# Layer 0's attention scores on two 64-row tiles of TensorE, with one key tile for both heads of a pair

## The chip, the cores and the metric

The kernel runs on all eight cores of one Trainium2 chip (two dies: cores 0 to 3 and 4 to 7). The metric is the device time of one execution, in microseconds, of its slowest core. Layer 0 is computed whole on every core; in layer 1 each core owns 128 of the 1024 tokens. No core waits for another.

## What is computed

The reference is a two-layer transformer block stack on 1024 tokens of width 256. What the change touches is the attention of layer 0:

```python
xn = _layernorm(x)                               # [1024, 256]
Qr, Kr = _rope(xn @ Wq.T), _rope(xn @ Wk.T)      # 16 heads of 16
scores = einsum('bhqd,bhkd->bhqk', Qr, Kr) * DH ** -0.5
scores = where(causal, finfo.min, scores)
pattern = softmax(scores)
heads  = einsum('bhqk,bhkd->bqhd', pattern, Vh)
x = x + heads @ Wo.T + ffn0(xn)                  # ffn0: signs of the weights, relu
# layer 1: attention with semantic and geometric scores, a mixture of experts
```

## The kernel before

**Operands of a score.** A head has 16 dimensions. To keep precision with F32R operands, query and key are split into a high and a low part and stacked along the contraction: 3 x 16 rows (high by high, high by low, low by high), and 2 more rows that add minus the row's maximum (its high and low part) to the score. That is 50 rows (`STACK_ROWS`). Two heads make a pair; head 0 of the pair has its rows at partitions 0 to 49 and head 1 at partitions 64 to 113 (`STACK` = 64). The queries of both heads share one tile of 128 partitions, `q`. The keys do not: `k` is a list of two tiles, and the tile of a head holds its 50 rows and zeros everywhere else. A matmul contracts all 128 partitions of `q` with those of `k[h]`, and the zeros remove the other head.

**Buffers.** Three pairs are in flight. Pair 0 (and 3 and 6) lies in `spare`, pair 1 (4, 7) has its queries in `xT_hi[:, 0]` and its two key tiles in `xT_lo`, pair 2 (5) has its queries in `xT_hi[:, 1]` and its keys in `spare[:, 3]` and `spare[:, 4]`. GpSimd clears all of them once, since the loads write 50 rows only: `spare` at the start of the kernel (L430, semaphore `cleared` of the first block), the others at the start of the attention's block (L807 to L809, `cleared` of the second). `load_pair` (L230 to L240) issues eight DMAs for a pair on SyncE: for each head and each of q and k, 16 rows (64 KB) and 34 rows (136 KB) out of a scratch tensor in HBM. SyncE issues pair 0's loads at the end of the projection block; in the attention's block it waits for `cleared` ahead of pair 1 and again ahead of pair 2, issues both pairs' loads, then the first K weights of layer 1 (`wk_raw`), and then, for each pair p, waits for the pair's maxima, issues four small DMAs that write the two shift rows (L717), waits until all exponentials of pair p-1 have their scores, and loads pair p+2.

**Steps of TensorE.** A planner (`attention_plan`) writes one list of steps, `PE_STEPS`, and each engine runs its part of it in order:

- "max" (L839): for a block of 128 queries and up to 512 keys, the scores of both heads, queries stationary, into two PSUM banks. VectorE then takes the row maxima (L774). There are 12 such pieces for a pair, 8 of which end on the diagonal.
- "shift" (L871): transposes the maxima of the pair; ScalarE and VectorE split them in two parts, and SyncE writes them into the two spare rows of `q`.
- "exp" (L892): the same scores transposed, keys stationary, up to 512 queries, again both heads into two banks; ScalarE applies the exponential (L755). There are 12 pieces for a pair in 9 units, 8 of them on the diagonal.
- A piece on the diagonal is followed by two bf16 matmuls (L821), one for each head, that add the causal mask: the identity and the mask, 128 rows by 128 columns.
- "mix" (L911): values by probabilities, in fp32, for four heads at once, each on 32 of the array's columns (a tile of 128 rows by 32 columns). "sum" (L921) and "spread" (L931) divide by the softmax's sum.
- "down" (L861): the second half of layer 0's feed-forward. Its 16 halves are put between the steps that come before the first "exp": one behind each max step of pair 0 and of the first pieces of pair 1.

The widths of a pair's 12 max pieces are 128, 256, 384, 512 (each twice, on the diagonal) and 512 (four times, off it), and the same for its exp pieces. The first max piece of a pair waits for its eight loads (`pair_in`), its first exp piece for the shift rows (`shifted`). The order of the max steps around pairs 3 and 4 is, in `PE_STEPS` (m is max, e is exp, M is mix): `e0.8 m2.5 e1.0 m2.6 m2.7 e1.1 M ... s2 m3.0 ... e1.8 m3.2 ... s3 m4.0`.

Of the kernel before, what the change touches and what calls it, by code (L numbers as in the profile page):

```python
# [17 lines left out]
F32 = mybir.dt.float32  # L18
# [84 lines left out]
def build(nc, d):  # L103

    with ExitStack() as ctx:
# [24 lines left out]
        v_all = sb("v_all", [P, NT, H0, 2 * DH0])  # L130
        spare = sb("spare", [P, 5, T], F32R)

        q_buf = [spare[:, 0, :], xT_hi[:, 0, :], xT_hi[:, 1, :]]
        k_buf = [[spare[:, 1, :], spare[:, 2, :]], [xT_lo[:, 0, :], xT_lo[:, 1, :]], [spare[:, 3, :], spare[:, 4, :]]]
        early["wo"] = sb("wo", [P, NG, D])
        with ExitStack() as a:
            ffn = project_layer0(nc, d, a, sb, bank, x, acc, xT_hi, xT_lo, ident, ident_bf, mask_bf, v_all,
                                 spare, rope_scratch, q_buf, k_buf, early)
        heads = sb("heads", [P, NG, T])
# [93 lines left out]
def load_pair(sp, rope_scratch, pair, q, k, loaded):  # L233


    for h in range(2):
        for which, dst in (("q", q), ("k", k[h])):
            src, hi, top = rope_scratch[which][2 * pair + h], HI_ROW[which], h * STACK
            sp.dma_start(dst[top:top + DH0, :].bitcast(F32), src[hi:hi + DH0, :]).then_inc(loaded, 16)
            sp.dma_start(dst[top + DH0:top + STACK_ROWS, :].bitcast(F32), src).then_inc(loaded, 16)  # L240


def project_layer0(nc, d, ctx, sb, bank, x, room, xT_hi, xT_lo, ident, ident_bf, mask_bf, v_all, spare,
                   rope_scratch, q_buf, k_buf, early):
# [45 lines left out]
    hid_lo_done = [sem("hid_lo_by_pool"), sem("hid_lo_by_dve")]  # L290
    stored, cleared = sem("stored"), sem("cleared")

# [4 lines left out]
    with nc.Block() as block:  # L297
        @block.sync
        def _(sp):
# [26 lines left out]
            sp.wait_ge(stored, STORES * 16)  # L326
            sp.wait_ge(cleared, 1)
            load_pair(sp, rope_scratch, 0, q_buf[0], k_buf[0], early["pair_in"][0])
# [99 lines left out]
        @block.gpsimd  # L428
        def _(pool):
            nc.gpsimd.memset(spare[:].bitcast(F32), 0.0).then_inc(cleared, 1)  # L430
            pool.wait_ge(w_hi_done, 1)
            nc.gpsimd.tensor_tensor(w_lo[:], w[:], w_hi[:].bitcast(F32), ALU.subtract).then_inc(w_lo_done, 1)
            pool.wait_ge(signs_done, 2)
            nc.gpsimd.memset(v_all[:], 1.0).then_inc(v_cleared, 1)
            for m in range(4):
                pool.wait_ge(rot_hi_done, m + 1)
                nc.gpsimd.tensor_tensor(part_lo[:, m, :], rot[m % 2][:], part_hi[:, m, :].bitcast(F32),
                                        ALU.subtract).then_inc(rot_lo_done, 1)
            for n in range(0, NU, 2):
                c, u = n // UT, n % UT  # L440
                pool.wait_ge(hid_hi_done, n + 1)
                nc.gpsimd.tensor_tensor(hid_lo[c][:, u, :], hid[n % NH],
                                        hid_hi[c][:, u, :].bitcast(F32), ALU.subtract).then_inc(hid_lo_done[0], 1)
# [173 lines left out]
def attend_layer0(nc, ctx, sb, bank, ident, ident_bf, mask_bf, v_all, rope_scratch, heads, q_buf, k_buf,  # L617
# [29 lines left out]
    for n, unit in enumerate(EXP_UNITS):  # L647
# [20 lines left out]
    averaged = sem("averaged")  # L668
    cleared, down_done, down_copied, down_scaled, x_added = (
        sem(n) for n in ("cleared", "down_done", "down_copied", "down_scaled", "x_added"))  # L670

# [30 lines left out]
    with nc.Block() as block:  # L702
        @block.sync
        def _(sp):
            for pair in range(1, NB):

                sp.wait_ge(cleared, pair + 1)
                load_pair(sp, rope_scratch, pair, q_buf[pair], k_buf[pair], pair_in[pair])
# [96 lines left out]
        def _(pool):  # L805

            nc.gpsimd.memset(xT_hi[:, 0, :].bitcast(F32), 0.0).then_inc(cleared, 1)  # L807
            nc.gpsimd.memset(xT_lo[:].bitcast(F32), 0.0).then_inc(cleared, 1)
            nc.gpsimd.memset(xT_hi[:, 1, :].bitcast(F32), 0.0).then_inc(cleared, 1)  # L809
            for n in range(NT):  # L810
# [6 lines left out]
        @block.tensor  # L817
        def _(pe):
            def masked(h, out, transposed, last):
                a, b = ident_bf[:], mask_bf[:]  # L820
                done = nc.tensor.matmul(out, *((b, a) if transposed else (a, b)), start=False, stop=True)  # L821
                if last is not None:
                    done.then_inc(last, 1)

            for name, at in PE_STEPS:
                if name == "max":
# [10 lines left out]
                    for h in range(2):  # L837
                        out = bank[:, S_BANK + slot_of(p, n) + h, 0:w]
                        last = nc.tensor.matmul(out, q[:, i * P:(i + 1) * P], k[h][:, low:low + w], start=True,  # L839
                                                stop=not diagonal)  # L840
# [33 lines left out]
                elif name == "exp":  # L874
# [8 lines left out]
                    for m, (j, c) in enumerate(EXP_UNITS[n]):  # L883
# [3 lines left out]
                        for h in range(2):  # L887
                            if m == 0 and t + h >= 3:

                                pe.wait_ge(exped, t + h - 2)  # L890
                            out = bank[:, E_BANK + (t + h) % 3, col:col + end - first]
                            last = nc.tensor.matmul(out, k[h][:, j * P:(j + 1) * P], q[:, first:end], start=True,  # L892
                                                    stop=not diagonal)
                            if final and not diagonal:
# [1044 lines left out]
```

## Time and profile before

| | us |
|---|---|
| time, median of 3 runs | 497.73 (496.81 to 498.98) |
| profiled execution, span of its slowest core (core 2) | 513.9 |
| spans of the eight cores in it | 491.4, 495.0, 513.9, 513.4, 492.1, 493.5, 488.1, 493.6 |

The profiled execution's own time is that of its slowest core, 513.9 us; cores 2 and 3 stand apart from the six others (488.1 to 495.0). Core 5 is a plain one of the six, and all rows below except the first are of it.

| part of the span, core 5 | us | TensorE busy |
|---|---|---|
| layer norm, projections, rotation, feed-forward up | 0 to 59.4 | |
| waiting for pair 0's operands | 59.4 to 67.3 | 0.02 |
| max of pairs 0 and 1, feed-forward down | 67.3 to 94.3 | 26.36 |
| no step ready | 94.3 to 98.7 | 0.01 |
| attention of all pairs | 98.7 to 262.6 | |
| output projection, norm | 262.6 to 272.6 | 8.13 |
| layer 1 | 272.6 to 493.5 | 196.09 |

How it is read: TensorE's records are matmuls and weight loads. The end of a matmul is modelled, so the price of one is read from the start of it to the start of the next, not from its length. "128\*128" is rows by columns of the array that an instruction uses. A bracket behind a row is the engine's idle time before it and what ended that.

### The profile page before, as it was taken

To read this page: it belongs to the slowest core of one execution; us is meant where nothing else is said; L and a number is where in the kernel's file an instruction comes from. 1 tells how busy PE (TensorE), PEld (TensorE's weight loads), DVE (VectorE), ACT (ScalarE), POOL (GpSimd) and SP (SyncE) were. 2 spreads that over 40 slices of the span, in tenths; PEclk is the share of its full clock that TensorE was granted. 3 is DMA by queue.
4 is the path that set the end of the run, shared out by engine and by line. 5 is a ranking of instruction groups with operands and counts; after the bars stand their busy time and mean duration, and the time that the engine had idled before them with its cause. 6 is when DMAs were issued, how large, how long until landed. Compare 5 with 4: busy or idle time off the path is not lost. (4 is left out here: it accounts for less than half of the span.)

```text
span 513.9 us, 6696 instructions; the slowest of 8 cores (488.1 to 513.9 us)
## 1 busy us (share of the span) xinstructions
PE 446.4 (87%) x2576; PEld 311.9 (61%) x2576; DVE 296.6 (58%) x550; ACT 188.7 (37%) x339; POOL 77.6 (15%) x58
## 2 busy tenths in 40 slices
PE   1479669689799999999997928889999999999997
PEld 1369458566556556555565826557777677667764
DVE  4679956277366566463118799977653852412332
ACT  1435501256345555546612621532324314312111
POOL 3245654300000000000001143212101100000000
PEclk9999969889899899899999969878888888888999
DMA  7716322101011021000007812031211111400263
GB/s 206 264 41 200 134 58 94 39 0 56 21 55 45 24 62 35 38 0 3 1 1 244 262 41 84 1 123 32 72 42 41 41 42 41 155 0 0 76 212 122
DMA packets 13022, 38.63 MB, mean 75 GB/s; under 512 B 2656, under 2 KB 4576, under 8 KB 12704
## 3 DMA queue, kind: packets, MB, share of 16 engines
q1 hardware_dynamic: 12992, 38.22, 23.9%
q8 instruction: 20, 0.33, 0.3%
q14 instruction: 10, 0.08, 0.1%
HBM read 33.62 MB, written 4.59 MB: 74 GB/s over the span
## 5 line engine op out<-in xcount | busy, mean ns | idle before, releaser
L774 DVE TENSOR_REDUCE b_maxes<-bank 128x2 f32<-128x1024 f32 (+2 forms) x96 | 89.6, 956 | 53.1 <-PE bank L839 27.5
L755 ACT ACTIVATE work<-bank 128x512 f32<-128x512 f32 x140 | 76.3, 596 | 77.6 <-PE bank L821 54.6
L1709 PE MATMUL bank<-xT_hi,spare 128*128 128x512 f32 x128 | 47.0, 437 | 9.9 <-DVE work L1553 9.4
L911 PE MATMUL bank<-work,v_all 128*32 128x512 f32 (+3 forms) x372 | 39.0, 497 | 0.1
L1709 PEld LDWEIGHTS bank<-xT_hi,spare 128*128 128x128 f32 x128 | 27.2, 213 | 16.5 <-issue 10.2
L1670 POOL TENSOR_TENSOR spare<-wk_raw,spare 128x1024 fp32r<-128x1024 f32 x4 | 9.6, 2395 | 181.1 <-ACT spare L1424 181.1
L1460 ACT COPY heads<-bank 128x512 f32<-128x512 f32 x16 | 9.4, 584 | 60.2 <-PE bank L1787 60.1
L839 PE MATMUL bank<-spare 128*128 128x512 f32 (+3 forms) x72 | 21.1, 384 | 10.7 <-DMA spare<-k_stack 10.7
L1802 PE MATMUL bank<-heads,acc 128*128 128x512 f32 (+3 forms) x64 | 29.0, 605 | 0.0
L1617 DVE CUSTOM_DVE_ANT_0 work<-bank,work 128x1024 f32<-128x1024 f32 x16 | 19.6, 1222 | 15.0 <-PE bank L1778 11.8
L1743 PE MATMUL bank<-work,xqT 128*128 128x384 f32 (+1 forms) x80 | 27.8, 494 | 0.0
L1709 PE MATMUL bank<-xT_lo,spare 128*128 128x512 f32 x64 | 27.2, 426 | 0.0
L892 PE MATMUL bank<-spare 128*128 128x512 f32 (+3 forms) x72 | 23.0, 410 | 4.7 <-DMA spare<-b_shift_lo 4.7
L1787 PEld LDWEIGHTS bank<-ident,work 128*128 128x128 f32 x128 | 17.7, 158 | 12.5 <-issue 9.3
L1681 POOL TENSOR_TENSOR x<-work 128x512 f32<-128x512 f32 x8 | 10.2, 1275 | 96.1 <-DVE work L1552 78.3
L1778 PE MATMUL bank<-v_all,work 128*128 128x512 f32 x32 | 19.1, 728 | 4.7 <-DVE work L1617 2.6
L892 PE MATMUL bank<-xT_hi,xT_lo 128*128 128x512 f32 (+3 forms) x72 | 22.1, 396 | 0.4 <-ACT work L755 0.4
L839 PE MATMUL bank<-xT_lo,xT_hi 128*128 128x512 f32 (+3 forms) x72 | 21.4, 395 | 1.1 <-DMA xT_lo<-k_stack 0.8
L1787 PE MATMUL bank<-ident,work 128*128 128x128 f32 x128 | 20.1, 309 | 2.4 <-DVEq L1598 2.4
L1452 ACT ACTIVATE work<-work 128x1024 f32<-128x1024 f32 x16 | 18.4, 1149 | 9.0 <-DVE work L1617 9.0
L839 PEld LDWEIGHTS bank<-spare 128*128 128x128 f32 x72 | 12.3, 205 | 14.6 <-DMA spare<-k_stack 11.3
L1743 PEld LDWEIGHTS bank<-work,xqT 128*128 128x128 f32 x80 | 15.9, 204 | 8.2 <-issue 2.8
(196 smaller groups left out, 894.2 us busy)
## 6 DMA issues: line engine op xcount, KB each, us to landing
work<-in_gu SPq DMA_DIRECT2D x8, 768.0 KB, 5.1
work<-in_down SPq DMA_DIRECT2D x8, 384.0 KB, 3.3
wk_raw<-in_w_k SPq DMA_DIRECT2D x4, 512.0 KB, 8.6
work<-in_w_q SPq DMA_DIRECT2D x4, 512.0 KB, 7.7
work<-in_w_v SPq DMA_DIRECT2D x4, 512.0 KB, 3.6
work<-in_w_o SPq DMA_DIRECT2D x4, 512.0 KB, 3.7
spare<-k_stack SPq DMA_DIRECT2D x10, 136.0 KB
xT_hi<-q_stack SPq DMA_DIRECT2D x10, 136.0 KB
```

The costliest lines, as they stand in the source:

```text
L755: nc.scalar.activation(probs(head, n), bank[:, E_BANK + t % 3, :], ACT.Exp, scale=SCALE0).then_inc(exped, 1)
L774: nc.vector.tensor_reduce(maxes[:, p % 2, c, :, i], bank[:, first:first + 2, 0:w], AX_X, ALU.max, negate=True).then_inc(maxed, 1)
L839: last = nc.tensor.matmul(out, q[:, i * P:(i + 1) * P], k[h][:, low:low + w], start=True, stop=not diagonal)
L892: last = nc.tensor.matmul(out, k[h][:, j * P:(j + 1) * P], q[:, first:end], start=True, stop=not diagonal)
L911: last = nc.tensor.matmul(bank[32 * h:32 * h + 32, O_BANK, first - c * CH:end - c * CH], v_all[:, j, g * GH + h, :], src, start=(j == 0), ...
L1452: nc.scalar.activation(probs[:, h % NPROBS, :], probs[:, h % NPROBS, :], ACT.Exp, scale=-1.0, bias=neg_max[:, h:h + 1], accum_out=row_sum[ ...
L1617: nc.vector.tensor_tensor_reduce(probs[:, h % NPROBS, :], bank[:, S_BANK:S_BANK + NC, :] .rearrange("p b t -> p (b t)"), mask, -1.0, 3.0e3 ...
L1709: last = nc.tensor.matmul(place(step, part), a[:, k, rows], b[:, k, cols], start=(k == 0 and n == 0), stop=(k == KT - 1 and n == 2))
L1743: last = nc.tensor.matmul(place(step, part)[:, 0:w], xqT[:, k, :], l1.gu[:, m % 2, at:at + w], start=(k == 0), stop=(k == KT - 1))
L1778: last = nc.tensor.matmul(bank[:, S_BANK + c, :], q[:, h, :], keys[g % 2][:, i, c * CH:(c + 1) * CH], start=True, stop=True)
L1787: last = nc.tensor.transpose(place(step)[:, b * NQ:(b + 1) * NQ], probs[:, h % NPROBS, j * P:(j + 1) * P], ident[:])
L1802: last = nc.tensor.matmul(view[:, :, j * QPB:NQ], xn[:, j, k * P:(k + 1) * P], src, start=(j == 0), stop=(j == NT - 1))
```

## The change

Each head's matmul is given its own 50 rows of `q` and `k` in place of all 128. Both heads' keys then fit in one tile, the first head's at partitions 0 to 49, the second's at 64 to 113, as the queries already lie. Nothing has to be zero any more: the four memsets and the waits for them go. `spare` shrinks from 5 to 4 tiles, and pair 2's keys move from `spare` to `xT_lo[:, 1]`; pair 1's are in `xT_lo[:, 0]`. The masks' matmuls, the mix, the order of all steps and the number and bytes of the DMAs stay.

```diff
-        spare = sb("spare", [P, 5, T], F32R)
+        spare = sb("spare", [P, 4, T], F32R)
...
-        k_buf = [[spare[:, 1, :], spare[:, 2, :]], [xT_lo[:, 0, :], xT_lo[:, 1, :]], [spare[:, 3, :], spare[:, 4, :]]]
+        k_buf = [spare[:, 1, :], xT_lo[:, 0, :], xT_lo[:, 1, :]]
...
     for h in range(2):
-        for which, dst in (("q", q), ("k", k[h])):
+        for which, dst in (("q", q), ("k", k)):
...
             sp.wait_ge(stored, STORES * 16)
-            sp.wait_ge(cleared, 1)
             load_pair(sp, rope_scratch, 0, q_buf[0], k_buf[0], early["pair_in"][0])
...
         def _(pool):
-            nc.gpsimd.memset(spare[:].bitcast(F32), 0.0).then_inc(cleared, 1)
             pool.wait_ge(w_hi_done, 1)
...
             for pair in range(1, NB):
-
-                sp.wait_ge(cleared, pair + 1)
                 load_pair(sp, rope_scratch, pair, q_buf[pair], k_buf[pair], pair_in[pair])
...
-            nc.gpsimd.memset(xT_hi[:, 0, :].bitcast(F32), 0.0).then_inc(cleared, 1)
-            nc.gpsimd.memset(xT_lo[:].bitcast(F32), 0.0).then_inc(cleared, 1)
-            nc.gpsimd.memset(xT_hi[:, 1, :].bitcast(F32), 0.0).then_inc(cleared, 1)
...
+            def rows(h):
+                return slice(h * STACK, h * STACK + STACK_ROWS)
+
...
-                        last = nc.tensor.matmul(out, q[:, i * P:(i + 1) * P], k[h][:, low:low + w], start=True,
+                        last = nc.tensor.matmul(out, q[rows(h), i * P:(i + 1) * P], k[rows(h), low:low + w], start=True,
                                                 stop=not diagonal)
...
-                            last = nc.tensor.matmul(out, k[h][:, j * P:(j + 1) * P], q[:, first:end], start=True,
-                                                    stop=not diagonal)
+                            last = nc.tensor.matmul(out, k[rows(h), j * P:(j + 1) * P], q[rows(h), first:end],
+                                                    start=True, stop=not diagonal)
```

## Rows read from the trace of the kernel before

**Rows 1.** The page's head: span of the slowest core.

```profile
span 513.9 us, 6696 instructions; the slowest of 8 cores (488.1 to 513.9 us)
```

**Rows 2.** Spans and mean granted TensorE clock of two cores.

```profile
core 1: 495.0 us, clock 0.945
...
core 5: 493.5 us, clock 0.945
```

**Rows 3.** Core 5, stretches: length, busy us (instructions) by engine, granted clock, DMA.

```profile
core 5: us, PE busy (x) PEld busy (x) DVE busy (x) ACT busy (x) POOL busy (x), PEclk, DMA share, GB/s
143.00:146.00 3.00, 3.00 (x26) 1.84 (x26) 1.82 (x2) 1.09 (x2) 0.00 (x0) 1.00 0.13 53
97.80:104.60 6.80, 5.91 (x24) 4.63 (x25) 1.87 (x3) 2.17 (x4) 0.00 (x0) 0.50 0.00 0
94.30:98.70 4.40, 0.01 (x1) 0.04 (x1) 0.23 (x1) 1.76 (x2) 1.44 (x2) 0.89 0.09 36
98.70:115.80 17.10, 15.86 (x84) 11.27 (x84) 11.50 (x15) 9.00 (x18) 0.00 (x0) 0.83 0.00 1
...
138.00:152.70 14.70, 14.70 (x103) 7.05 (x103) 9.29 (x11) 7.39 (x14) 0.00 (x0) 1.00 0.17 57
...
216.40:262.60 46.20, 45.31 (x391) 25.81 (x395) 15.59 (x23) 23.86 (x45) 0.00 (x0) 0.96 0.01 2
```

**Rows 4.** Core 5, timeline of TensorE: start us, us, line, out<-in, shape [idle before <-releaser].

```profile
67.28 0.47 PE L839 MATMUL bank<-spare 128*128 128x128 f32 x1 [7.93 <-DMA spare<-k_stack]
...
98.69 0.76 PE L892 MATMUL bank<-spare 128*128 128x512 f32 x1 [4.42 <-DMA spare<-b_shift_lo]
...
129.92 0.69 PE L839 MATMUL bank<-spare 128*128 128x128 f32 x2 [3.30 <-DMA spare<-k_stack]
...
195.96 0.42 PE L839 MATMUL bank<-spare 128*128 128x128 f32 x2
...
216.44 0.44 PE L839 MATMUL bank<-xT_lo,xT_hi 128*128 128x128 f32 x2 [0.83 <-DMA xT_lo<-k_stack]
```

**Rows 5.** Core 5, timeline of SyncE's queue: the first load of four pairs.

```profile
69.34 0.31 SPq L239 DMA_DIRECT2D xT_hi<-q_stack  x1
...
115.80 0.33 SPq L239 DMA_DIRECT2D spare<-q_stack  x1
...
181.25 0.31 SPq L239 DMA_DIRECT2D spare<-q_stack  x1
...
201.87 0.31 SPq L239 DMA_DIRECT2D xT_hi<-q_stack  x1
```

**Rows 6.** Core 5, groups by shape: the mix; busy us, mean ns.

```profile
L911 PE MATMUL bank<-work,v_all 128*32 128x512 f32 x188 | 25.1, 603 | 0.1
```

**Rows 7.** Core 5, timeline of TensorE around 113 us: score groups between masks.

```profile
112.27 0.29 PE L821 MATMUL bank<-mask_bf,ident_bf 128*128 128x128 bf16 x2
112.37 0.59 PE L839 MATMUL bank<-spare,xT_hi 128*128 128x384 f32 x2
112.80 0.29 PE L821 MATMUL bank<-mask_bf,ident_bf 128*128 128x128 bf16 x2
...
113.45 0.29 PE L821 MATMUL bank<-ident_bf,mask_bf 128*128 128x128 bf16 x2
113.54 0.71 PE L839 MATMUL bank<-spare,xT_hi 128*128 128x512 f32 x2
114.10 0.28 PE L821 MATMUL bank<-mask_bf,ident_bf 128*128 128x128 bf16 x2
```

**Rows 8.** Core 5, timeline of TensorE around 143 us: masks, scores and a mix.

```profile
142.59 0.28 PE L821 MATMUL bank<-ident_bf,mask_bf 128*128 128x128 bf16 x2
142.68 0.42 PE L892 MATMUL bank<-xT_hi,spare 128*128 128x128 f32 x2
142.94 0.29 PE L821 MATMUL bank<-ident_bf,mask_bf 128*128 128x128 bf16 x2
...
143.81 0.28 PE L821 MATMUL bank<-mask_bf,ident_bf 128*128 128x128 bf16 x2
144.03 1.06 PE L911 MATMUL bank<-work,v_all 128*32 128x512 f32 x8
```

**Rows 9.** Core 5, GpSimd: a memset on its timeline, and its wait at the start.

```profile
67.51 1.80 POOL L808 MEMSET xT_lo<- 128x2048 f32 x1
...
POOL a_w_lo L432 <- ACT a_w_hi L335: 8.0, 1, 8.0
```

More of the change, by code:

```diff
@@ L137, in build @@
             ffn = project_layer0(nc, d, a, sb, bank, x, acc, xT_hi, xT_lo, ident, ident_bf, mask_bf, v_all,
-                                 spare, rope_scratch, q_buf, k_buf, early)
+                                 rope_scratch, q_buf, k_buf, early)
         heads = sb("heads", [P, NG, T])
@@ L240, in load_pair, with project_layer0 @@
             sp.dma_start(dst[top + DH0:top + STACK_ROWS, :].bitcast(F32), src).then_inc(loaded, 16)
-def project_layer0(nc, d, ctx, sb, bank, x, room, xT_hi, xT_lo, ident, ident_bf, mask_bf, v_all, spare,
+def project_layer0(nc, d, ctx, sb, bank, x, room, xT_hi, xT_lo, ident, ident_bf, mask_bf, v_all,
                    rope_scratch, q_buf, k_buf, early):
@@ L290, in project_layer0 @@
     hid_lo_done = [sem("hid_lo_by_pool"), sem("hid_lo_by_dve")]
-    stored, cleared = sem("stored"), sem("cleared")
+    stored = sem("stored")
     STEPS = 3
@@ L668, in attend_layer0 @@
     averaged = sem("averaged")
-    cleared, down_done, down_copied, down_scaled, x_added = (
-        sem(n) for n in ("cleared", "down_done", "down_copied", "down_scaled", "x_added"))
+    down_done, down_copied, down_scaled, x_added = (
+        sem(n) for n in ("down_done", "down_copied", "down_scaled", "x_added"))
     MAX_FORMS = [(score_chunks(i)[c][1], score_chunks(i)[c][0] + score_chunks(i)[c][1] == (i + 1) * P)
```

## Prediction

> **What bounds the kernel now.** I read the spans of the cores first [rows 1, 2]. The slowest core of the profiled execution took 513.9 us, but it sits on a die whose cores lost time late in the span, in layer 1, which the change does not touch. Core 5, of the other die, took 493.5 us, and I cost the change on core 5; a microsecond there is a microsecond of the median (497.7 us), which lies 2.7 us above the highest core of that kind (495.0).
>
> Second, busy time by stretch [rows 3]. Layer 0's attention runs from 67.3 to 262.6 us. From 138.0 to 152.7 TensorE is busy 14.70 of 14.70 us, while VectorE has 9.29 and ScalarE 7.39; from 216.4 to 262.6 it is busy 45.31 of 46.20. So TensorE is the engine that sets the pace.
>
> Third, what ended TensorE's idle time [rows 4]. It stands still at 98.69 for 4.42 us (pair 0's shift rows, by DMA), at 129.92 for 3.30 us and at 216.44 for 0.83 us, these two for the rows of pairs 3 and 7; pair 5 waits in the same way. The DMA queue's view gives the start of those loads [rows 5]: 115.80 and 201.87 us. From the first issue to the first matmul it is 14.1 and 14.6 us. Meanwhile the DMA share is 0.13, which is 2 of 16 DMA engines, at 53 GB/s [rows 3]: the tail of a load runs on two engines. Pair 6 is issued at 181.25 and its first matmul starts at 195.96, 14.7 us later and without a wait, so its slack over 14.1 is only 0.6 us [rows 4, 5]; pair 4 is alike (its window is 138.0 to 152.7). So for pairs 3 to 7 the stretch from "exponentials of pair n-3 issued" to "first matmul of pair n" is a DMA of 14.1 us, and a faster TensorE cannot shorten it beyond that slack. These five windows cover 70 of the 195 us.
>
> **Part 1: two heads on two row tiles.** There are 12 max and 12 exp pieces in each of 8 pairs, 192 groups, each two matmuls (one for each head) of the same width; together 192 groups have 73,728 columns per head. Before, the second head's matmul streams after the first's. If the two 64-row tiles run side by side, one of the two streams goes: 73,728 / 2.4 GHz = 30.7 us. No row shows two row tiles. The nearest one is the mixing step's four column tiles: 188 matmuls of 603 ns each occupy 25.1 us, 133 ns each, so about four run at once [rows 6]. I take full overlap; the other end is none (a rival below).
>
> What it costs: the masks (identity times mask, bf16, all 128 rows) stay on the full array, and 128 of the 192 groups are followed by them. The mixing step shows what a change of tiling costs. From the start of two masks to the next score matmul it is 0.09 us with no change of tiling (142.59 to 142.68), but 0.22 us to the first mix (143.81 to 144.03) [rows 8]: 0.13 more, of which 0.03 is the load of 32 weight columns at the pace of 1.2 columns per ns (a 128-column score group is bound by its loads at that pace), and 0.10 the emptying of the array. Bounds for the same between full array and row tile: 0 (nothing empties) and 0.19 (twice the column tiles' price). I take 0.10 going in, plus a weight load that can no longer be hidden, and 0.10 to 0.14 going out.
>
> By group, from mask start to mask start: before, 384 columns take 0.53 us (112.27 to 112.80), 512 take 0.65 (113.45 to 114.10), 128 take 0.35 (142.59 to 142.94) [rows 7, 8]; minus both streams (0.32, 0.43, 0.11) and the masks (0.11) that leaves 0.10 to 0.13 of overhead. After, the overhead is 0.10 + 0.107 (a 128-column load at that pace) + 0.10 to 0.14 = 0.31 to 0.35. So a masked 128-column group goes from 0.35 us to between 0.47 and 0.51, a 512-column one stays at 0.65, and only the 64 unmasked groups of 512 columns gain outright, 0.2 us each. Summed: 112 groups come in from masks or other full-array work, at 0.09 more = 10.1 us; 42 follow a mix and already pay; 38 follow another score group and pay nothing; 137 go out to full-array work, at 0.10 to 0.14 = 13.7 to 19.2. Net TensorE work: -30.7 + 10.1 + 13.7 to 19.2 = -6.9 to -1.4 us.
>
> Where it counts: outside the five windows lie the stretch from 98.7 to 115.8, the four short ones behind each window (129.9 to 138.0 is one) and the last from 216.4 on. By the order of steps they hold 36,352 columns (-15.1 us), 61 ways in (+5.5) and 71 ways out (+7.1 to +9.9): -2.5 to +0.3; I take **-1.3 us**, just on the better side of the middle, since part of a load may still hide. Inside the windows the rest of the gain turns into longer waits for pairs 3, 5 and 7, except for the 0.6 us of slack of pairs 4 and 6: **-1.2 us**.
>
> The Trainium skill, TensorE: Matmul & The Clock Gate, Part 3 (Measured speedup vs the span model), gives 3.07x for four row tiles of 32 rows, not 4x; no run here shows it. By that efficiency, 0.77, an estimate for two tiles saves only 0.35 of the 0.5, so 9 us less work would go in all, about 4.6 on the path, and the time would be 495.9 us; that is inside the rival "nothing to see" below.
>
> **Part 2: the memsets and the waits on them.** The spare tile's memset at the start goes; GpSimd's next step there waits 8.0 us for ScalarE anyway [rows 9], so it is worth 0. In the attention's block, SyncE issues pair 1's first load at 69.34, behind GpSimd's memset, which ends at 67.51 + 1.80 = 69.31; before that it stood still [rows 5, 9]. Without it the 16 loads of pairs 1 and 2 start at about 66.6. They queue on the two DMA engines, which are still busy with pair 0 to 67.2 (the first matmul's wait ends at 67.28) [rows 4], so the chain moves 2.6 us. Behind it are queued the first K weights of layer 1 and pair 0's shift rows, which release the first exponential at 98.69: that becomes 96.1. TensorE has its own work before that: it stops at 94.3 [rows 3]; its 16 groups there stand alone between full-array matmuls, lose 5,888 / 2.4 = 2.5 us and gain 14 ways in at 0.17 and 16 out at 0.12, +1.9 us, so 96.2. The first exponential moves from 98.7 to 96.2: **-2.5 us**. The DMAs themselves stay: eight per pair, of the same bytes, with pair 2's keys landing in another tile. The engines that waited behind the memsets (GpSimd's own first scaling) had been idle.
>
> **Part 3: the clock.** From 97.8 to 104.6 the granted clock is 0.50, the lower level (1.2 GHz), behind the 4.40 us in which TensorE did 0.01 us [rows 3]. With that idle time closed to near nothing the dip may vanish: 5.9 us of work would take 2.95. From 98.7 to 115.8 VectorE is busy 11.50 of 17.10, so it would let most of it pass. Bounds 0 and -2.9; other stretches with no such gap (138.0 to 152.7) show 1.00, others have a dip behind a wait as short as 0.83 us, so I take half: **-1.4 us**. The waits before pairs 3, 5 and 7 remain and grow by under 1 us, with their dips.
>
> **Sum:** -1.3 - 1.2 - 2.5 - 1.4 = -6.4 us; core 5 goes to 487.1, the median to **491.3 us** (-1.3%).
>
> **Rivals.**
> (a) Switching is cheap. At 0.06 rather than 0.10 to 0.12, 132 ways on the path give 5.3 to 7.9 us more, and the dip at 98 goes whole (1.5 more): about 482 to 484.5, and I take 484. For it: a drain may overlap with the next weight load. Against: rows 8.
> (b) Switching costs 0.19. 132 ways at 0.07 more are +9.4 outside the windows, +2.6 in windows without slack, +2.8 ahead of the first exponential: 506 us. The point from which it decides is about 0.13 us a way (the gain of 6.4 over some 190 ways that count is 0.034 above my value), so this is the mechanism that ends on the slower side, in the masked groups of 128 and 256 columns. The Trainium skill, TensorEngine Tiling, Key Properties, says that changing the tiling mode drains the engine; rows 8 agree for column tiles, with 0.13 us, and by this rule alone the change loses wherever a group is narrow.
> (c) The row tiles do not overlap, or the first head is not put on a row tile. Then 15.1 us come back outside the windows, 5.7 inside them, 2.5 ahead of the first exponential, beside the switches: 514.6 us. For it: no row shows row tiles. Against: rows 6.
> (d) Nothing to see. Overlap is partial or ways out cost the upper end and the dip stays: the first exponential's 2.5 us less what TensorE's stretches lose, 495.3 to 499.
> (e) The granted clock falls oftener, since TensorE now stands still some 0.1 us at each of 249 switches. Each further stretch of 6.8 us at 0.50 costs 3.4: two give 498, four 505.
>
> **How the numbers follow.** The forecast (-3 to -9 us) gets 0.44, (a) 0.16, (d) 0.17, (b) 0.11, (c) 0.07, (e) 0.05, evenly on both sides of the bound. 0.5%, about what a measurement of this kernel tells from no change, is 2.5 us: faster means below 495.2, slower above 500.2. Faster: 0.44 + 0.16 = 0.60. Same: 0.17 + 0.03 = 0.20. Slower: 0.11 + 0.07 + 0.02 = 0.20. The range takes in (a) from 484, the forecast, (d) and the milder half of (e), to 502; what is left out is (b), (c) and the rest.
>
> **What would show it.** The two matmuls of a group start within some 10 ns (overlap) or a stream apart (c). Mask to score rises from 0.09 to about 0.19 us. A masked 128-column group takes 0.47 to 0.51, a 512-column one 0.65. Pair 1's first load is issued near 66.6, the first exponential starts near 96.2, and the clock from 96 to 103 is 1.00 or 0.50. First issue to first matmul is still 14.1 us for pairs 3 to 7, with TensorE's waits at least as long as now. I am wrong if a group costs other than this, or if the windows are not held by the DMA.

## The result, and the profile after

| | before | after |
|---|---|---|
| time, median of 5 runs each, us | 497.79 (496.81 to 498.98) | 523.76 (520.8 to 526.97) |
| ratio of times | | 1.0511, 95% interval 1.046 to 1.0563 |

The changed kernel is 26.0 us slower; the forecast was 6.4 us faster. It lies above the range too. In some executions of any of these kernels the cores of one die show a lower granted clock than the others and the time is some per cent longer: such executions are left out of all ratios, and where too few others remain there is no interval.

The page of the profiled execution of the changed kernel, whose slowest core is core 1: the head, the line of busy times, and the granted clock in 40 slices.

```profile
span 522.0 us, 6691 instructions; the slowest of 8 cores (503.0 to 522.0 us)
...
PE 466.7 (89%) x2576; PEld 290.6 (56%) x2576; DVE 295.1 (57%) x550; ACT 188.4 (36%) x339; POOL 69.5 (13%) x54
...
PEclk9989959955559855985567999788899999999999
```

The same line of the page of the kernel before:

```profile
PEclk9999969889899899899999969878888888888999
```

The fives are new: one stands at the sixth slice, where the kernel before has a 6, four in a row from the ninth to the twelfth (104 to 157 us), and the last at the twentieth (to 261 us), where layer 0's attention ends. The view of the cores shows both dies alike, at 0.86 where [rows 2] had 0.945:

```profile
core 5: 514.0 us, clock 0.867
...
die 0 (median of its cores): 510.6 us, clock 0.868
die 1 (median of its cores): 514.8 us, clock 0.861
```

Core 5 by stretches, in the columns of [rows 3]. After the change:

```profile
97.80:104.60 6.80, 6.70 (x40) 3.39 (x40) 4.54 (x6) 4.39 (x7) 1.36 (x2) 0.83 0.00 0
98.70:115.80 17.10, 16.20 (x79) 7.74 (x75) 12.21 (x15) 9.18 (x18) 0.54 (x1) 0.61 0.00 1
100.00:260.00 160.00, 153.68 (x1080) 70.84 (x1079) 82.48 (x106) 72.71 (x140) 0.00 (x0) 0.73 0.09 27
290.00:480.00 190.00, 170.77 (x799) 124.37 (x798) 128.73 (x302) 68.73 (x124) 29.89 (x20) 0.95 0.25 82
```

Before it:

```profile
100.00:260.00 160.00, 152.20 (x1220) 92.56 (x1219) 85.01 (x110) 81.98 (x156) 0.00 (x0) 0.93 0.09 27
290.00:480.00 190.00, 170.79 (x787) 124.67 (x787) 124.11 (x281) 65.99 (x122) 27.58 (x19) 0.96 0.23 76
```

Layer 1 is as it was (0.95 against 0.96). From 100 to 260 us TensorE is as busy as before, 154 of 160 us against 152, but gets through 1080 matmuls instead of 1220. It isn't waiting longer; it works at the lower of the clock's two levels, 1.2 GHz, much of the time. The second line after the change matters most: from 98.7 to 115.8 TensorE is busy 16.20 of 17.10 us, more than the 15.86 of [rows 3], and the granted clock is 0.61 where it was 0.83. So the clock falls while TensorE has work, not behind an idle gap. The dip behind the old gap, from 97.8 to 104.6, did shrink: 0.83 where [rows 3] has 0.50.

For each run below I give the length of the attention (from the start of ScalarE's first exponential to the end of its last) and how much of it the clock's records have at the lower level, as medians of the eight cores: before 160.6 us with 17.5 at the lower level; after 185.4 with 110.9. The attention grew by 24.8 us, nearly all of the 26.0.

Now the steps of the prediction in the timeline of TensorE, core 5, in a stretch at the full clock (start, length):

```profile
140.28 0.28 PE L817 MATMUL bank<-ident_bf,mask_bf 128*128 128x128 bf16 x2
140.49 0.33 PE L888 MATMUL bank<-xT_hi,xT_lo 50*128 50x128 f32 x2
140.75 0.28 PE L817 MATMUL bank<-ident_bf,mask_bf 128*128 128x128 bf16 x2
140.97 0.50 PE L835 MATMUL bank<-spare 50*128 50x512 f32 x2
141.40 0.28 PE L817 MATMUL bank<-mask_bf,ident_bf 128*128 128x128 bf16 x2
141.61 1.06 PE L907 MATMUL bank<-work,v_all 128*32 128x512 f32 x8
```

And at the lower level, 28 us earlier:

```profile
112.55 0.40 PE L817 MATMUL bank<-ident_bf,mask_bf 128*128 128x128 bf16 x2
112.88 0.80 PE L835 MATMUL bank<-xT_lo,xT_hi 50*128 50x512 f32 x2
113.61 0.40 PE L817 MATMUL bank<-mask_bf,ident_bf 128*128 128x128 bf16 x2
```

The tile is 50\*128, so the change does what it says. The two 512-column matmuls last 0.50 us together, where they lasted 0.71 [rows 7]: the difference, 0.21, is one stream of 512 columns at 2.4 GHz. The two heads overlap fully. Mask to score takes 0.21 us (it was 0.09); a masked 128-column group takes 0.47 (140.28 to 140.75) and a 512-column one 0.65 (140.75 to 141.40). At the lower level the same 512-column group takes 1.06 us (112.55 to 113.61), so there 1 - 0.65/1.06 = 39% of the time is the clock's. The cores of this execution agree, as they differ in little but the clock: core 1 has 192.9 us of attention with 129.7 at the lower level, core 2 has 171.8 with 78.5, which is 0.41 us of attention for each microsecond at the lower level.

Last, the loads. SyncE's queue, then TensorE's first exponential step, then the view of TensorE's waits from 120 to 285 us:

```profile
68.31 0.31 SPq L239 DMA_DIRECT2D xT_hi<-q_stack  x1
```

```profile
97.68 0.51 PE L888 MATMUL bank<-spare 50*128 50x512 f32 x2 [0.57 <-ACT b_ffn_out L731]
```

```profile
PE bank L835 <- DMA xT_lo<-k_stack: 4.4, 3, 2.1
```

The first exponential waits no longer for the shift rows ([rows 4] had 4.42 us). The waits for the rows of pairs 3 to 7 are 4.4 us in three, where the kernel before has 5.4 in three (3.3, 1.3 and 0.8 us).

### The profile page after: what moved, and what is told of

The parts are those of the page before. It is cut to its first block and busy times, and to the rows that moved or that the text cites. A ratio compares the mean times of both kernels' runs of the same rounds, so it can differ in the third digit from the quotient of the medians.

```text
span 522.0 us, 6691 instructions; the slowest of 8 cores (503.0 to 522.0 us)
## 1 busy us (share of the span) xinstructions
PE 466.7 (89%) x2576; PEld 290.6 (56%) x2576; DVE 295.1 (57%) x550; ACT 188.4 (36%) x339; POOL 69.5 (13%) x54
## 5 line engine op out<-in xcount | busy, mean ns | idle before, releaser
L907 PE MATMUL bank<-work,v_all 128*32 128x512 f32 (+3 forms) x372 | 55.2, 678 | 0.4 <-DVE heads L797 0.4
L1705 PE MATMUL bank<-xT_hi,spare 128*128 128x512 f32 x128 | 44.7, 417 | 7.9 <-DVE work L1549 7.4
L888 PE MATMUL bank<-xT_hi,xT_lo 50*128 50x512 f32 (+3 forms) x120 | 34.5, 558 | 0.0
L835 PE MATMUL bank<-xT_lo,xT_hi 50*128 50x512 f32 (+3 forms) x120 | 32.7, 562 | 1.7 <-DMA xT_lo<-k_stack 1.6
L888 PEld LDWEIGHTS bank<-xT_hi,xT_lo 50*128 50x128 f32 x120 | 15.2, 242 | 26.8 <-issue 17.3
L835 PE MATMUL bank<-spare 50*128 50x512 f32 (+3 forms) x72 | 17.6, 501 | 7.9 <-DMA spare<-k_stack 7.9
L835 PEld LDWEIGHTS bank<-xT_lo,xT_hi 50*128 50x128 f32 x120 | 15.1, 258 | 16.7 <-issue 7.7
L1798 PE MATMUL bank<-heads,acc 128*128 128x512 f32 (+3 forms) x64 | 24.0, 517 | 0.0
L888 PE MATMUL bank<-spare 50*128 50x512 f32 (+3 forms) x72 | 22.0, 564 | 0.7 <-ACT b_ffn_out L731 0.6
L817 PE MATMUL bank<-ident_bf,mask_bf 128*128 128x128 bf16 x128 | 22.6, 272 | 0.0
L817 PE MATMUL bank<-mask_bf,ident_bf 128*128 128x128 bf16 x128 | 22.3, 268 | 0.0
```

Of the source, the lines that this page charges most:

```text
L835: last = nc.tensor.matmul(out, q[rows(h), i * P:(i + 1) * P], k[rows(h), low:low + w], start=True, stop=not diagonal)
L888: last = nc.tensor.matmul(out, k[rows(h), j * P:(j + 1) * P], q[rows(h), first:end], start=True, stop=not diagonal)
L907: last = nc.tensor.matmul(bank[32 * h:32 * h + 32, O_BANK, first - c * CH:end - c * CH], v_all[:, j, g * GH + h, :], src, start=(j == 0), ...
L1705: last = nc.tensor.matmul(place(step, part), a[:, k, rows], b[:, k, cols], start=(k == 0 and n == 0), stop=(k == KT - 1 and n == 2))
L1798: last = nc.tensor.matmul(view[:, :, j * QPB:NQ], xn[:, j, k * P:(k + 1) * P], src, start=(j == 0), stop=(j == NT - 1))
```

## The experiments

Two causes come into question for the lower clock. **R:** the matmuls use fewer of the array's rows, 50 at a time where it was 128. **E:** the array empties and stands still for some 0.1 us at each change between the full array and a row tile, which is what rival (e) said. The expectations call them by these letters.

**1. Masks on the row tiles.** Each head's mask is added by two matmuls of 64 rows, one on each row tile, with both heads at work in each turn. This needs the identity and the mask once more with their halves swapped (four DMAs and two copies at the start). Nothing then changes the tiling between a mask and a score.

```diff
-            def masked(h, out, transposed, last):
...
+            def masked_pair(outs, transposed, last, each):
+                ident_sw, mask_sw = early["swap"][1]
+                for turn in range(2):
+                    cols = slice(0, P)
+                    for h in range(2):
+                        part = slice(h * STACK, (h + 1) * STACK)
+                        a, b = (ident_bf, mask_bf) if turn == h else (ident_sw, mask_sw)
+                        if transposed:
+                            a, b = b, a
+                        done = nc.tensor.matmul(outs[h][:, cols], a[part, :], b[part, cols], start=False,
+                                                stop=turn == 1)
...
```

> The changed kernel with each head's mask contracted on that head's own row tile, in two turns of 64 rows (tiles with swapped halves are loaded for it), so that TensorE changes its tiling only around the mix, the sums and the down steps. Theory E (emptying: TensorE stands empty at some 250 changes of tiling, and the clock follows that): with 128 ways out and about 84 ways in gone, the granted clock comes back to 0.92 or more and the time falls below the kernel before, 482 to 492 us. Theory R (rows: a matmul on a 64-row tile counts for less with the clock's monitor than one on all rows): now even the masks are on row tiles, the clock stays at 0.87 or falls, and only the switches' own 0.1 to 0.2 us each are saved: 500 to 515 us.

> The kernel with the masks on the row tiles (50 rows contracted), for an interval, which the first call did not give: 491 us, ratio to the kernel before 0.985 to 0.993.

Measured: e1 491.25 and 491.42 us in the two of its four executions that count; e10, the same kernel again, 489.22 us (488.88 to 490.56), ratio 0.9874 (0.9834 to 0.9913). Of e10, TensorE's timeline, its waits from 96 to 262 us, and the stretch from 100 to 260:

```profile
142.75 0.39 PE L906 MATMUL bank<-xT_hi,xT_lo 50*128 50x512 f32 x2
142.98 0.40 PE L853 MATMUL bank<-spare 50*128 50x512 f32 x2
143.21 0.23 PE L834 MATMUL bank<-mask_bf,ident_bf 64*128 64x128 bf16 x1
```

```profile
PE bank L853 <- DMA xT_lo<-k_stack: 8.2, 3, 3.3
...
PE bank L853 <- DMA spare<-k_stack: 1.9, 1, 1.9
```

```profile
100.00:260.00 160.00, 145.95 (x1500) 82.41 (x1498) 84.81 (x113) 81.70 (x157) 0.00 (x0) 0.83 0.09 28
```

A pair of 512-column matmuls now goes every 0.23 us. The switches around the masks are gone, and the kernel beats the one before by 1.3%. The attention has 51.2 us at the lower level, not 110.9: the clock rose too, though the scores still use 50 rows. So the switches have a part in it. But 0.83 isn't the 0.93 of before, so E does not explain all of it.

**2. Switches alone.** In the kernel before, each mask is made of four matmuls of 32 columns, which all together use all of the array; the scores keep their 128 rows.

```diff
             def masked(h, out, transposed, last):
-                a, b = ident_bf[:], mask_bf[:]
-                done = nc.tensor.matmul(out, *((b, a) if transposed else (a, b)), start=False, stop=True)
+                a, b = (mask_bf, ident_bf) if transposed else (ident_bf, mask_bf)
+                for c in range(4):
+                    cols = slice(32 * c, 32 * c + 32)
+                    done = nc.tensor.matmul(out[cols, :], a[:, cols], b[:], start=False, stop=True)
```

> The kernel before, scores on all 128 rows as they were, but each mask is added by four matmuls on 32-column tiles, which brings as many changes of tiling (about 250) as the changed kernel has. Theory E: the clock falls to about 0.87 on the cores, 525 us or more. Theory R: the clock stays at 0.93 to 0.95, and the time grows by the switches alone: 250 x 0.1 to 0.2 us, six tenths of it on the path: 512 to 528 us. The clock tells them apart, not the time.

Measured: ratio 1.0299 (1.0208 to 1.039). Timeline of TensorE and the stretch from 100 to 260:

```profile
143.19 0.29 PE L823 MATMUL bank<-ident_bf,mask_bf 128*32 128x128 bf16 x8
143.42 0.44 PE L894 MATMUL bank<-xT_hi,xT_lo 128*128 128x128 f32 x2
143.78 0.30 PE L823 MATMUL bank<-ident_bf,mask_bf 128*32 128x128 bf16 x8
144.01 0.74 PE L841 MATMUL bank<-spare 128*128 128x512 f32 x2
144.68 0.29 PE L823 MATMUL bank<-mask_bf,ident_bf 128*32 128x128 bf16 x8
```

```profile
100.00:260.00 160.00, 155.81 (x1783) 86.72 (x1781) 83.65 (x106) 75.20 (x145) 0.00 (x0) 0.95 0.10 28
```

Masked groups cost 0.59 and 0.90 us where they cost 0.35 and 0.65 [rows 7, 8], 0.24 to 0.25 more. That is the way in and the way out together, with whatever the six additional matmuls of the masks take. The time follows. But the clock is 0.95, and 17.7 us of the attention are at the lower level, as before the change. E by itself falls: from 60 to 272 us core 5's records have 298 changes of tiling here, 330 in the changed kernel and 103 in the kernel before, and with the whole array at work between them they don't lower the clock. The Trainium skill, TensorE: Matmul & The Clock Gate, Part 1 (A second HAM failure mode), tells of a kernel whose clock drops because TensorE idles for short moments between groups; this kernel's trace does not show that, with 0.95 at its switches. The Trainium skill, TensorEngine Tiling (Array Packing), Key Properties, says that a change of the tiling mode drains the engine; the 0.24 us agree.

**3. Rows alone.** The kernel before, on the full array, with its zeros, masks and buffers; only the row counts are cut. Head 0 contracts 66 rows and head 1, whose rows end there, 114. What is left out are products with the zeros of the key tiles. There is no new switch and no overlap.

```diff
+            def upto(h):
+                return slice(0, STACK + 2 if h == 0 else STACK + STACK_ROWS)
...
-                        last = nc.tensor.matmul(out, q[:, i * P:(i + 1) * P], k[h][:, low:low + w], start=True,
+                        last = nc.tensor.matmul(out, q[upto(h), i * P:(i + 1) * P], k[h][upto(h), low:low + w], start=True,
...
-                            last = nc.tensor.matmul(out, k[h][:, j * P:(j + 1) * P], q[:, first:end], start=True,
+                            last = nc.tensor.matmul(out, k[h][upto(h), j * P:(j + 1) * P], q[upto(h), first:end], start=True,
```

> The kernel before, but head 0's score matmuls contract 66 rows and head 1's 114, still on the full array, one after the other, with the same columns, order, loads and no new change of tiling. Theory R: fewer rows in use alone take clock away: from 0.95 to 0.90 to 0.93, half-clock time before 285 us from 41 to 50 to 90 us, and 2 to 5% more time, 505 to 520 us. Rival (the clock follows the time that TensorE streams, whatever the rows; row tiles lost it because the stream got shorter): nothing changes, 0.95 and 497 us.

Measured: ratio 1.0245 (1.0213 to 1.0277). Groups by shape, the timeline of TensorE at the full clock, and the stretch:

```profile
L842 PE MATMUL bank<-spare 66*128 66x512 f32 x18 | 8.0, 444 | 0.0
...
L842 PE MATMUL bank<-spare 114*128 114x512 f32 x18 | 7.1, 396 | 0.0
```

```profile
142.11 0.29 PE L824 MATMUL bank<-mask_bf,ident_bf 128*128 128x128 bf16 x2
142.20 0.59 PE L895 MATMUL bank<-xT_hi,xT_lo 66*128 66x384 f32 x2
142.64 0.29 PE L824 MATMUL bank<-ident_bf,mask_bf 128*128 128x128 bf16 x2
142.74 0.42 PE L895 MATMUL bank<-xT_hi,xT_lo 66*128 66x128 f32 x2
142.99 0.29 PE L824 MATMUL bank<-ident_bf,mask_bf 128*128 128x128 bf16 x2
```

```profile
100.00:260.00 160.00, 156.28 (x1192) 95.92 (x1193) 84.33 (x108) 80.87 (x154) 0.00 (x0) 0.88 0.09 27
```

At the full clock a masked group of 384 columns takes 0.53 us and one of 128 takes 0.35 (142.11 to 142.64 to 142.99), exactly as in [rows 7, 8]. Only the rows of the scores' matmuls differ, and the kernel is 2.5% slower, at 0.88 instead of 0.93. The attention has 43.4 us at the lower level (17.5 before). In this profile cores 0 to 3 stand a little apart; on cores 4 to 7 alone the attention is 166.2 us with 41.1 at the lower level, where the kernel before has 160.0 and 16.5 on the same four. Fewer rows lower the clock on their own.

**4. More rows, with the switches kept.** The changed kernel with the memsets and waits put back (e3, again as e9), and on top of it 64 rows contracted instead of 50 (e4): rows 50 to 63 of each half are zeros.

```diff
             def rows(h):
-                return slice(h * STACK, h * STACK + STACK_ROWS)
+                return slice(h * STACK, (h + 1) * STACK)
```

> The changed kernel with the four memsets and the waits for them put back (part 2 undone). The first load of pair 1 goes back to about 69.3 us. If the early loads bring what the forecast said, this run is 1 to 2.5 us slower than the changed kernel; if TensorE's own steps ahead of the first exponential (now on row tiles and partly at the lower clock) take the place of that wait, within 1 us of it.

> The changed kernel with the memsets and their waits back, beside the changed kernel. The early loads brought 1.5 us in the kernel before (where the queue decides the first exponential). In the changed kernel TensorE's own steps come first, partly at the lower clock: within 0.5% (2.6 us) of it, if anything slower. If it is 4 us slower or more, as the earlier comparison across chips had it, the waiting for the loads also feeds the low clock there.

> As the run with the memsets back, but each head contracts all 64 rows of its tile (rows 50 to 63 are zero). Theory R in the form that the monitor counts rows in use: a little more clock, 0.88 instead of 0.86, and 2 to 6 us less than the run with the memsets back. Theory E, or R with whole tiles counted: the same clock and the same time within 0.5%.

Measured: e3 527.79 us in the one of its six executions that counts; e9 525.94, median of all four (522.89 to 531.99); e4 505.02 us, ratio 1.0176 (1.009 to 1.0262). The stretch of e9, then of e4:

```profile
100.00:260.00 160.00, 154.54 (x1037) 69.87 (x1035) 82.61 (x105) 70.44 (x136) 0.00 (x0) 0.70 0.09 27
```

```profile
100.00:260.00 160.00, 153.60 (x1138) 71.19 (x1139) 83.42 (x106) 77.54 (x150) 0.00 (x0) 0.79 0.09 27
```

Between e9 and e4 only 14 rows of zeros for each head differ. They take the attention from 184.9 to 169.8 us and its part at the lower level from 109.4 to 63.8: 15 us gained by multiplying zeros. The two ran on different chips, on which the kernel before took 495.7 and 496.4 us; e3, on the chip of e4, is 22.8 us slower than it. The expectation, 2 to 6 us, was far too low.

**5. The change once more.**

> The changed kernel itself, on the same chip and in the same rounds as the two next ones, as their reference. 520 to 527 us, clock 0.85 to 0.88.

Measured: ratio 1.0558 (1.044 to 1.0676), the clock 0.874 and 0.888 on the two dies. Against e9's 525.94 it is 522.34, both medians of four: the worth of Part 2 inside the changed kernel can't be told from the spread (515 to 532 us over the two).

**6. Part 2 alone, in the kernel before.** In the attention's block only the two tiles of pair 1's keys are cleared, one by GpSimd and one by VectorE; the wait of pair 2 goes.

> Part 2 nearly alone: the kernel before with full rows and padded key tiles, but without the memsets of the query tiles, and with pair 1's two key tiles zeroed side by side by GpSimd and VectorE, so that the loads of pairs 1 and 2 are issued at about 67.6 us rather than 69.3. If the queue on the two DMA engines decides the first exponential, it starts 1.5 us earlier (97.2 on a core like core 5) and the time falls by 1.5 us, or by up to 3 if the dip of the clock behind it shrinks; if not, nothing changes.

Measured: ratio 0.997 (0.9952 to 0.9989), so 1.5 us faster, as expected. TensorE's wait for the shift rows, 4.42 us in [rows 4], is now:

```profile
PE bank L894 <- DMA spare<-b_shift_lo: 1.8, 1, 1.8
```

**7. Both remedies.** Masks on the row tiles (1) and 64 rows (4); the key tiles are cleared, and pair 0's queries with them.

> Masks on the heads' own row tiles, and all 64 rows of a tile contracted (the key tiles are zeroed again, the query tiles not, so pair 1's loads wait for one memset of 0.95 us). Theory R (the granted clock follows the rows in use times the columns streamed): both remedies add up, the clock goes from 0.91 to about 0.94, the half-clock time before 285 us from 65-89 to 40-55 us, and the time to 480 to 486 us, the fastest so far. Rival (the gain of the 64 rows came from what the early loads or the queue did, not from the clock): within 0.5% of the run with masks on rows, 491 us, at its clock of 0.91.

Measured: 489.16 us, ratio 0.9853 (0.9838 to 0.9869). That is e10's time (489.22), as the rival expected; the lower level is down from 51.2 to 39.3 us, as R did. Its stretch, and TensorE's waits from 96 to 262 us:

```profile
100.00:260.00 160.00, 140.40 (x1477) 78.81 (x1475) 83.84 (x110) 80.39 (x156) 0.00 (x0) 0.84 0.10 28
```

```profile
PE bank L858 <- DMA xT_lo<-k_stack: 8.1, 3, 3.3
PE bank L858 <- DMA spare<-k_stack: 7.5, 2, 5.5
```

From 100 to 260 us TensorE is busy 5.5 us less than in e10, and it waits 15.6 us for the rows of the pairs, where e10 waits 10.1: what was gained went into the windows of the loads, as the prediction had them. From a pair's first load to its first matmul it is 13.7 to 15.0 us for all five pairs on core 5.

**8. The loads, with and without the row tiles.** Each 34-row load is issued as two, of 32 and 2 rows (12 DMAs for a pair in place of 8); e11 is 7 with it, e12 the kernel before with it.

```diff
-PAIR_LOADS = 8 * 16
+PAIR_LOADS = 12 * 16
...
-            sp.dma_start(dst[top + DH0:top + STACK_ROWS, :].bitcast(F32), src).then_inc(loaded, 16)
+            for a, b in ((0, 2 * DH0), (2 * DH0, MEMORY_ROWS)):
+                sp.dma_start(dst[top + DH0 + a:top + DH0 + b, :].bitcast(F32), src[a:b, :]).then_inc(loaded, 16)
```

> The run with 64 rows and the masks on row tiles (489.2 us), with each load of 34 rows issued as one of 32 and one of 2 rows. 34 rows land on 2 of the 16 DMA engines; 32 should spread over 16. If the waits of 1.8 to 5.5 us ahead of pairs 3 to 7 are where that kernel's gain went (the windows held by the DMA, as the forecast had them), they vanish, TensorE's steps go on end to end and the time falls by 8 to 15 us, to 474 to 481 us. If the windows were held by something else, it stays at 489.

> The control: the kernel before with the same split of its loads. Its waits for those loads are 3.3, 1.3 and 0.8 us ahead of pairs 3, 5 and 7 and part of the 4.4 us ahead of the first exponential, and three dips of the clock stand behind them: 5 to 12 us less, 486 to 492 us. The difference between the two runs is then what row tiles are worth once no load holds the windows: 8 to 14 us.

Measured: e11 468.13 us (466.06 to 468.63), ratio 0.9427 (0.9398 to 0.9455); e12 476.93 us, ratio 0.9617 (0.9592 to 0.9643). Both gained more than expected. From 100 to 240 us, e11:

```profile
100.00:240.00 140.00, 133.65 (x1487) 74.06 (x1485) 83.60 (x113) 80.56 (x156) 0.00 (x0) 0.93 0.12 32
```

and e12, with the load of pair 6 from its first issue to its last packet:

```profile
100.00:240.00 140.00, 137.53 (x1180) 82.02 (x1182) 82.14 (x108) 79.49 (x152) 0.00 (x0) 1.00 0.11 31
...
165.80:172.70 6.90, 6.90 (x52) 3.26 (x51) 3.97 (x6) 3.17 (x6) 0.00 (x0) 1.00 0.46 122
```

The same load in the kernel before:

```profile
181.20:194.90 13.70, 13.70 (x95) 6.91 (x93) 9.17 (x10) 6.51 (x12) 0.00 (x0) 1.00 0.19 62
```

The load takes 6.9 us in place of 13.7, at a DMA share of 0.46 in place of 0.19. From 96 to 262 us neither e11 nor e12 has a wait of TensorE for the rows of a pair left. And e12 has not one microsecond of its attention at the lower level. The Trainium skill, DMA: Bandwidth & Descriptors (Why a DMA increments its semaphore by 16 and not by 1), says that a transfer runs on the largest number of engines, up to 16, that divides its slowest dimension; that is 2 for 34 rows and 16 for 32. The trace agrees for 34 rows: a share of 0.13 in the tail of the load [rows 3] is 2 of 16. For 32 rows it shows only that there are more than 2. e11 against e12 is what 64-row tiles with all masks on them are worth when no load is in the way: about 9 us. It is a net figure: the attention is 11.2 us shorter, though 20.5 us of it are at the lower level where e12 has none, and the first exponential comes 3.7 us later (98.3 against 94.7, medians of the cores).

All kernels in one table; attention and lower level are in us, medians of the cores of the profiled execution, and e1 and e3 are the kernels of e10 and e9:

| kernel | ratio | attention | at the lower level |
|---|---|---|---|
| before | 1 | 160.6 | 17.5 |
| changed | 1.0511 | 185.4 | 110.9 |
| e8, changed again | 1.0558 | 176.7 | 90.5 |
| e9, + memsets | (525.94 us) | 184.9 | 109.4 |
| e4, + memsets, 64 rows | 1.0176 | 169.8 | 63.8 |
| e10, + masks on row tiles | 0.9874 | 155.3 | 51.2 |
| e5, e10 + 64 rows | 0.9853 | 154.5 | 39.3 |
| e11, e5 + split loads | 0.9427 | 134.9 | 20.5 |
| e2, before + switches | 1.0299 | 174.0 | 17.7 |
| e6, before, 66 and 114 rows | 1.0245 | 167.1 | 43.4 |
| e7, before + early loads | 0.997 | 159.7 | 16.8 |
| e12, before + split loads | 0.9617 | 146.1 | 0.0 |

## Why the prediction was wrong

**The step that failed is Part 3, the clock.** The prediction took the clock for something that dips behind idle time, and so gave the change 1.4 us for a smaller gap. The gap did close (4.42 to 0.57 us) and the dip behind it shrank (0.50 to 0.83 from 97.8 to 104.6), but over 98.7 to 115.8 the clock went from 0.83 to 0.61. What it left out, a term put at nothing without a reason, is that the change itself takes rows out of use. The attention has 93.4 us more at the lower level, and it grew by 24.8 us. What such a microsecond costs can be estimated in three ways: 0.25 us from e6 (6.2 us more attention for 24.6 more at the lower level, cores 4 to 7), 0.33 from e4 against e9 (15.1 for 45.6), 0.41 between the cores of the changed kernel. By these the clock cost 23 to 38 us, nearly all of the loss or more than it; what all else brought, from 1 us lost to 13 gained, the runs don't fix.

**Rival (e)** had the sign and the place but neither the full cause nor the size. It named the 0.1-us stops as the cause; e2 has nearly as many and keeps the clock, and only together with fewer rows do they seem to count (e10). It priced two to four more stretches of 6.8 us; there were 93.4 us. Its 0.05 was the only chance given to a falling clock. Rival (c), 514.6 us, came nearest in time, by a mechanism that did not occur.

**Part 1: its prices at the full clock held.** Full overlap: 0.50 us for a pair instead of 0.71. Mask to score 0.21 (forecast about 0.19), the masked 128-column group 0.47 (0.47 to 0.51), the 512-column one 0.65 (0.65). Rival (c) is out, and (a) and (b) with it at the full clock. e2 shows what switches can do by themselves: 13.4 us more attention at an unchanged clock. Whether the sum of -1.3 us outside the windows was right can't be read from the changed kernel, since hardly a stretch there ran at the full clock throughout.

**The five windows: right, then hidden by the clock.** In the changed kernel the three windows that end in a wait measure 14.1, 13.9 and 15.1 us (pairs 4, 5 and 7, core 5), so they are held by the DMA as forecast. The waits, though, fall from 5.4 to 4.4 us, since work at the lower level fills the windows; so "at least as long as now" doesn't hold. In e10 and e5, with TensorE faster, they grow to 10.1 and 15.6 us. e12 shows what faster loads are worth without any change to TensorE's work: 3.8% of the time, of which 14.5 us are in the attention (with the dips of the clock behind the waits, 17.5 to 0 us) and the rest ahead of the first exponential. The 14.1 us of a load were taken as given, though the prediction read the two engines and the 53 GB/s itself.

**Part 2: the chain moved, its worth was smaller.** Pair 1's first load should go out at 66.6 and did so at 68.31 on core 5, but that core reached pair 0's first matmul 1.4 us later too (68.65 instead of 67.28). Counted from that matmul the issue went from +2.1 to -0.3 us on core 5, and from +2.1 to -0.6 as the median of the cores, which is the 2.7 us forecast. The first exponential of the median core came at 99.5 (and 98.2 in e8) instead of 100.5: 1.0 to 2.3 us of the 2.5 (1.0 on core 5, from 98.69 to 97.68). In the kernel before, the same thing alone was worth 1.5 us (e7), where TensorE still waited 1.77 us for the shift rows.

**What stays open.** Fewer rows alone lower the clock (e6), 14 rows of zeros more raise it (e4), and switches alone leave it (e2). On row tiles, though, taking the switches around the masks away raised it as well (from 110.9 to 51.2 us at the lower level, e10). In e2 both heads' columns still pass one after the other through all rows; on row tiles they pass at once, and a group has less streaming in it for the same stop. Whether that is the reason, and how much of the changed kernel's loss is due to the rows alone, no run separates. Nor was the overlap tried without the cut in rows.

## What to carry to other kernels

Taking rows out of a matmul is not free even where its duration stays the same: before and after such an edit, compare the granted clock of the stretch, and where it falls, try contracting zeros up to the tile's 64 rows, and keep every matmul between the packed ones (masks, transposes) on the same tiling. A wait that a profile puts down to a load is worth a look at the DMA share before any work on the engine that waits: here a load of 34 rows ran on 2 engines of 16, and one more DMA for the two odd rows of each load was worth more (3.8%) than the change to the array at its best (about 9 us, 2%).

## What the runs showed of the hardware

- The granted clock depends on the rows in use: the same instructions at 66 and 114 rows instead of 128 had 0.88 instead of 0.93 from 100 to 260 us, +2.5% in time (e6); 64 rows instead of 50 on row tiles had 0.79 instead of 0.70, with 15 us less of attention (e4 against e9).
- It can stay down while TensorE is busy 95% of the time: 0.61 with 16.20 of 17.10 us busy.
- Some 200 more changes of tiling at full rows (298 for 103) cost 0.24 us for each masked group and 3.0% of the time, but nothing of the clock: 0.95 (e2).
- Two heads on two row tiles overlap fully: two 512-column matmuls last 0.50 us together instead of 0.71, and such pairs follow each other every 0.23 us (changed kernel, e10).
- The kernel whose TensorE no longer waits for the rows of pairs 3 to 7, with all 128 rows in use, kept 1.00 from 100 to 240 us at 98% busy (e12); on 64-row tiles, with those waits gone too, it was 0.93 (e11).
- The tail of a load in parts of 34 rows ran at a DMA share of 0.13 and 53 GB/s; with 32 and 2 rows in their place the whole load took 6.9 us instead of 13.7 (e12).
